# Attention scores computed in pairs of heads on two row tiles, with the masks of the maximum pass added by VectorE

## The chip, the cores and the metric

The kernel runs on one core of a Trainium2 chip. The metric is the device time of one execution in microseconds (us); the median of three runs is 4098.8 us. The work goes to five engines with queues of their own: TensorE for matrix products (PE; its weight loads are listed apart as PEld), VectorE (DVE), ScalarE (ACT), GpSimd (POOL) and SyncE (SP, which issues transfers here). TensorE writes into PSUM, which has eight banks of 512 fp32 columns on 128 partitions; VectorE and ScalarE read them out.

## What is computed

Two layers over x of 16 sequences, 512 tokens, 128 channels. Each layer normalises the tokens, takes a branch `s` and a gate `g` from them, and adds their product. In layer 0 the branch is a recurrent time mix, and the gate comes from dense attention with a feed-forward part plus a mixture of 8 experts; in layer 1 the branch is attention, and the gate comes from 16 experts. The part that the change touches is the causal softmax attention in both layers, with 16 heads of 8 dimensions in layer 0 and 8 heads of 4 dimensions (three of a score, one of an added term) in layer 1:

```
scores = q @ k.T (scaled)                       # 512 x 512 per head
scores = where(causal, scores, -inf)
attn   = softmax(scores, axis=-1)
out    = attn @ v
...
x = x + s * silu(g)                             # per layer
```

## The kernel before

One sequence ("row" of the batch) at a time goes through a pipeline of stages. `front` (lines 128 to 138) is transposition, router, queries and keys, experts, and the **maximum pass** of the attention; `back` (lines 142 to 166) is the **exponential pass** of the row before, its values, and the rest up to the output. A loop runs `next` of row i+2, `front` of row i+1 and `back` of row i, with the steps merged into one fixed order by `merged` (line 90) from the shares in `PACE` (line 75). All engines walk through the same merged list, so each engine's order is fixed when the program is built. Two halves of the list matter here. In the first, front steps up to the experts run among the exponential pass (back). In the second, the maximum pass (front) runs among the end of the back part. In layer 0, no expert stands between the maximum steps, only the output projection, the feed-forward part and the transposes of the row before; in layer 1 six experts are spread among them.

Queries and keys are split into three bf16 parts and stacked by transfers over DRAM (line 480) into `Q` and `K`: half of the heads lie from partition 0, the other half from partition 64, each head with 48 rows in layer 0 and 24 in layer 1. The transfers of a row may start only when the last score matmul of the row before has read the stacks, and the first maximum step waits for them (line 606). The maximum pass goes over the heads in blocks of 128 queries: one matmul of the scores (L615) and one of a 128x128 mask through a bf16 identity (L616) into one PSUM bank, which VectorE reduces to a maximum per query (L1070). The maxima, split in three, become three more rows of `Q`, so that the exponential pass gets the scores less the maximum from a matmul of 51 (27) rows (L639); a mask matmul follows each (L641), and ScalarE writes the exponentials from the bank to SBUF (L831). Ten banks make a group of four heads, and `values` (L666) multiplies a group with V. The experts' matmuls are fp32 (L539 for gate, up and weight, L600 for down); so is the feed-forward part of layer 0 (L539 into `back`, L697).

PSUM is handed out in rings: three banks for `front`, three for `back`, one for the experts' sum and one for values (line 317). A use of a bank waits until the use three places before has been read out: `claim` on TensorE, `filled` on the reader. Each line of the ring is one semaphore pair.

## Time and profile before

| | |
|---|---|
| Median of 3 runs (4090.0 to 4110.4) | 4098.8 us |
| Span of the profiled execution, first to last instruction | 4092.1 us |
| TensorE matmuls busy | 3735.8 us, 91% |
| VectorE busy | 2250.6 us, 55% |
| ScalarE busy | 1267.1 us, 31% |
| Maximum pass on TensorE: scores L615, masks L616 | 584.8 us and 396.1 us, 1536 matmuls each |
| Exponential pass on TensorE: scores L639, masks L641 | 522.4 us and 377.1 us, 1536 matmuls each |
| Maxima on VectorE, L1070 | 663.6 us, 1056 instructions |
| Exponentials on ScalarE, L831 | 553.6 us, 960 instructions |

The table is of one profiled execution; its own time has no other record than its span. Busy times are sums of durations, and matmuls of one queue overlap, so the duration of one is longer than its step: the start of one to the start of the next says what it costs. The granted clock of TensorE is given as a share of 2.4 GHz; 0.5 is its lower level, 1.2 GHz. Layer 0 takes the first 2.5 ms of the span, layer 1 the rest.

### The profile page before, as it was taken

Reading aid. Unit: us, or ns where it says so; the run is one execution under the profiler, and the core shown is the slowest. Engines: PE = TensorE matmul, PEld = TensorE weight load, DVE = VectorE, ACT = ScalarE, POOL = GpSimd, SP = SyncE. Lnnn points to the kernel's source line nnn. Section 1 sums busy time; section 2 is a strip of 40 time slices with the busy share of each in tenths; the row PEclk is TensorE's granted clock in tenths of the full one; section 3 lists DMA queues with packets and bytes.
Section 4 is the critical chain, followed back from the end, with each engine's and each line's share of the span. In section 5 each row is a group of like instructions: output and inputs, shape, how many; then the busy total and the mean of one; then the engine's idle time right before and its main releaser. Section 6 shows DMA issues by size and latency. Waiting matters only on the chain. (4 is left out here: it accounts for less than half of the span.)

```text
span 4092.1 us, 45950 instructions
## 1 busy us (share of the span) xinstructions
PE 3735.8 (91%) x14788; PEld 1474.5 (36%) x14788; DVE 2250.6 (55%) x4419; ACT 1267.1 (31%) x2405; POOL 264.2 (6%) x308
## 2 busy tenths in 40 slices
PE   6899899899899898898898985999999999999999
PEld 2333333333333333333333332333333333333333
DVE  5555565555555555555555635555555555555553
ACT  0422431431431432332342341233333333333332
POOL 0110110110110110110110000000000000000000
PEclk7767877867767768777786877999999999999998
DMA  2000000000000000000000002000000000000000
GB/s 65 30 15 18 32 14 18 32 14 18 32 14 18 32 14 24 26 14 24 26 19 20 24 7 53 15 14 15 17 14 14 14 14 16 14 14 14 14 14 13
DMA packets 85796, 83.93 MB, mean 21 GB/s; under 512 B 6636, under 2 KB 79004, under 8 KB 82428
## 3 DMA queue, kind: packets, MB, share of 16 engines
q1 hardware_dynamic: 64724, 71.20, 5.6%
q10 hardware_dynamic: 20968, 11.70, 1.0%
q14 instruction: 82, 0.67, 0.1%
q8 instruction: 22, 0.36, 0.0%
HBM read 57.19 MB, written 25.69 MB: 20 GB/s over the span
## 5 line engine op out<-in xcount | busy, mean ns | idle before, releaser
L1070 DVE TENSOR_REDUCE row_max<-front 128x1 f32<-128x512 f32 (+3 forms) x1056 | 663.6, 641 | 304.6 <-PE front L616 267.0
L615 PE MATMUL front<-k_stack,q_stack 48*128 48x256 bf16 (+7 forms) x1536 | 584.8, 381 | 124.2 <-DMA k_stack<-qk_scratch 121.5
L831 ACT ACTIVATE probs<-back 128x512 f32<-128x512 f32 x960 | 553.6, 596 | 399.2 <-PE back L641 362.1
L639 PE MATMUL back<-q_stack,k_stack 51*128 51x512 bf16 (+7 forms) x1536 | 522.4, 340 | 22.7 <-DVE x_out L1189 13.2
L539 PE MATMUL front<-xnT,we_gate 128*128 128x512 f32 x768 | 478.2, 709 | 0.0
L539 PE MATMUL front<-xnT,we_up 128*128 128x512 f32 x768 | 455.4, 679 | 13.4 <-DVE gated_e L1046 9.4
L600 PE MATMUL experts_sum<-hidden_e,we_down 128*128 128x512 f32 x768 | 456.8, 679 | 4.6 <-DVE hidden_e L1062 4.6
L616 PE MATMUL front<-future_key,identb 128*128 128x128 bf16 x1536 | 396.1, 258 | 0.0
L1046 DVE SCALAR_TENSOR_TENSOR gated_e<-gated_e,front 128x512 f32<-128x512 f32 x192 | 131.5, 685 | 458.9 <-ACT gated_e L778 458.3
L641 PE MATMUL back<-past_query,identb 128*128 128x128 bf16 x1536 | 377.1, 245 | 0.0
L1050 DVE SCALAR_TENSOR_TENSOR gated_e<-gated_e,front 128x512 f32<-128x512 f32 x384 | 264.0, 687 | 186.0 <-PE front L539 138.8
L1062 DVE TENSOR_TENSOR hidden_e<-gated_e,front 128x512 f32<-128x512 f32 x384 | 261.3, 687 | 177.6 <-PE front L539 117.1
L615 PEld LDWEIGHTS front<-k_stack,q_stack 48*128 48x128 bf16 (+1 forms) x1536 | 148.1, 96 | 462.1 <-issue 298.5
L781 ACT ACTIVATE gated_e<-front 128x512 f32<-128x512 f32 x192 | 114.9, 598 | 563.5 <-PE front L539 563.1
L639 PEld LDWEIGHTS back<-q_stack,k_stack 51*128 51x128 bf16 (+1 forms) x1536 | 144.5, 94 | 360.3 <-issue 236.1
L616 PEld LDWEIGHTS front<-future_key,identb 128*128 128x128 bf16 x1536 | 153.6, 100 | 332.9 <-issue 267.9
L539 PEld LDWEIGHTS front<-xnT,we_up 128*128 128x128 f32 x768 | 166.7, 219 | 245.5 <-issue 202.4
L641 PEld LDWEIGHTS back<-past_query,identb 128*128 128x128 bf16 x1536 | 150.1, 98 | 277.8 <-issue 220.5
L666 PE MATMUL values_bank<-probs,v 128*32 128x512 f32 (+3 forms) x3072 | 247.0, 464 | 0.0
L789 ACT ACTIVATE hidden_f<-back 128x512 f32<-128x512 f32 x64 | 38.2, 597 | 571.8 <-PE back L539 571.8
L539 PE MATMUL back<-hT,w 128*128 128x512 f32 x256 | 210.7, 972 | 0.7 <-ACT hT L753 0.7
L778 ACT ACTIVATE gated_e<-front 128x512 f32<-128x512 f32 x192 | 114.7, 597 | 223.5 <-PE front L539 223.5
(176 smaller groups left out, 3231.5 us busy)
## 6 DMA issues: line engine op xcount, KB each, us to landing
qk_scratch<-parts SPq DMA_DIRECT2D x32, 384.0 KB, 2.9
q_stack<-qk_scratch SPq DMA_DIRECT2D x32, 192.0 KB
k_stack<-qk_scratch SPq DMA_DIRECT2D x32, 192.0 KB
x_in<-in_x SPq DMA_DIRECT2D x16, 256.0 KB, 18.8
q_stack<-qk_scratch SPq DMA_DIRECT2D x32, 128.0 KB
k_stack<-qk_scratch SPq DMA_DIRECT2D x32, 128.0 KB
x_res<-in_x SPq DMA_DIRECT2D x16, 256.0 KB, 3.5
between<-x_out ACTq DMA_DIRECT2D x16, 256.0 KB, 3.9
```

Of the source, the lines that this page charges most:

```text
L539: pe.matmul(slot.tile[0:rows, :], w, src, start=True, stop=True).then_inc(slot.full, 1)
L600: pe.matmul(SUM.tile[:], we_down[:, e, :], hidden_e[:, e % 2, :], start=(e == 0), stop=last)\
L615: pe.matmul(slot.tile[:, c0:c0 + keys], q, k, start=True, stop=False)
L616: mm = pe.matmul(slot.tile[:, c0 + i * P:c0 + keys], identb[:], future_key[:], start=False, stop=True)
L639: pe.matmul(dst, K[p0:p0 + rows, j, kb * P:(kb + 1) * P], Q[p0:p0 + rows, j, kb * P:T], start=True, stop=False)
L641: return pe.matmul(dst[:, 0:P], identb[:], past_query[:], start=False, stop=True)
L666: mm = pe.matmul(OUT.tile[32 * c:32 * c + 32, kb * P:T], V[:, kb, 4 * g + c, :], src, start=(kb == 0), stop=(kb == 2), skip_group_check=True)
L831: act.activation(probs[:, g % 2, u, :], slot.tile[:], ACT.Exp).then_inc(slot.taken, 1)
L1046: dve.scalar_tensor_tensor(out=t, in0=t, scalar=1.0, in1=gate_slot.tile[:], op0=ALU.add, op1=ALU.mult).then_inc(gate_slot.taken, 1)
L1050: dve.scalar_tensor_tensor(out=t, in0=t, scalar=0.5 if e < by_tanh else 1.0, in1=up.tile[:], op0=ALU.mult, op1=ALU.mult).then_inc(up.taken, 1)
L1062: dve.tensor_tensor(hidden_e[:, e % 2, :], gated_e[:, e % LEAD[layer], :], weight.tile[:], ALU.mult)\
L1070: dve.tensor_reduce(row_max[:, i, h0:h0 + heads], src[:, :, 0:(i + 1) * P], AX.X, ALU.max)\
```

## The change

The heads are laid out so that even heads lie in the lower half of the stacks (partitions 0 to 63) and odd heads in the upper (64 to 127). A step of the maximum or the exponential pass now takes **a pair of banks**, one for an even head and one for an odd one, claims both, and issues the matmuls of the two in turn, so that neighbours use different row tiles and different banks.

The maximum pass has no mask matmul any more. VectorE's reduction (L1070) becomes a `tensor_tensor_reduce` per head, which adds the mask from SBUF (`future_key`, now fp32 and 512 wide, zero but for the last 128 columns), writes the sum as bf16 to a scratch tile `scanned`, and gives the maximum. It is built as two instructions, the pass over the columns and a read of the result. Where one reduction took two or four heads, there are now two or four such passes.

The masks of the exponential pass stay on TensorE, but each is cut into slices of 64 contraction rows (layer 0) or 32 (layer 1), so that it uses the same kind of row tile as the score matmul before it; one slice covers both masks of a bank where there are two.

```diff
-def max_units(heads):
+def max_pairs(heads):
     out = []
     for i, n in ((3, 1), (2, 1), (1, 2), (0, 4)):
-        out += [(i, h, n) for h in range(0, heads, n)]
+        out += [(i, j, n) for j in range(0, heads // 2, n)]
...
+def score_pieces(q, side):
+    if q == 4:
+        return [(0, side, 2), (256, 2 + side, 2)]
+    c = 2 * (q // 2) + side
+    return [(0, c, 0)] if q % 2 == 0 else [(0, c, 1), (384, c, 3)]
...
-         "stacks": 1.5, "v": 9, "max": 6, "max_split": 1.4, "max_rows": 10, "rwkv_proj": 46.8, "max_load": 5,
-         "exp": 9, "values": 30, "turn": 10, "attnT": 15, "oproj": 60, "hT": 45, "ffn": 15, "ffn_down": 9,
+         "stacks": 1.5, "v": 9, "max": 12, "max_split": 1.4, "max_rows": 10, "rwkv_proj": 46.8, "max_load": 5,
+         "exp": 18, "values": 30, "turn": 10, "attnT": 15, "oproj": 60, "hT": 45, "ffn": 15, "ffn_down": 9,
...
-            back_a += [("exp", g, u) for u in range(5)]
+            back_a += [("exp", g, q) for q in range(3)]
...
-            back_a += [("exp", g, u) for u in range(5, 10)]
+            back_a += [("exp", g, q) for q in range(3, 5)]
...
+    SPAN = (64, 32)[layer]
...
-                        src = max_dram.rearrange("(s h) t -> s h t", s=PARTS)[:, half * J:(half + 1) * J, :]
+                        src = max_dram.rearrange("(s j two) t -> two s j t", s=PARTS, two=2)[half, :, 0:J, :]
...
+                def masks(slots_of, mask, columns, count):
+                    for part in range(P // SPAN):
+                        for side in range(2):
+                            p0 = 64 * side
+                            rhs = mask[p0:p0 + SPAN, part:part + 1, :]
+                            if count > 1:
+                                rhs = rhs.to_broadcast([SPAN, count, P])
+                            mm = pe.matmul(columns(slots_of[side].tile), ident_rows[p0:p0 + SPAN, part, :], rhs,
+                                           start=False, stop=part == P // SPAN - 1, skip_group_check=True)
+                            if part == P // SPAN - 1:
+                                mm.then_inc(slots_of[side].full, 1)
...
-                    slot = front[("max", n)]
-                    slot.claim(pe, row, ("max", n))
-                    keys = (i + 1) * P
+                    pair = [front[("max", n, side)] for side in range(2)]
+                    for side in range(2):
+                        pair[side].claim(pe, row, ("max", n, side))
+                    keys, wide = (i + 1) * P, T // count
                     for c in range(count):
-                        p0, j, c0 = 64 * ((h0 + c) // J), (h0 + c) % J, c * (T // count)
-                        q = Q[p0:p0 + COPIES * D, j, i * P:(i + 1) * P]
-                        k = K[p0:p0 + COPIES * D, j, 0:keys]
-                        pe.matmul(slot.tile[:, c0:c0 + keys], q, k, start=True, stop=False)
-                        mm = pe.matmul(slot.tile[:, c0 + i * P:c0 + keys], identb[:], future_key[:],
-                                       start=False, stop=True)
-                    mm.then_inc(slot.full, 1)
+                        for side in range(2):
+                            p0 = 64 * side
+                            q = Q[p0:p0 + COPIES * D, j0 + c, i * P:(i + 1) * P]
+                            k = K[p0:p0 + COPIES * D, j0 + c, 0:keys]
+                            mm = pe.matmul(pair[side].tile[:, c * wide:c * wide + keys], q, k, start=True, stop=True)
+                            if c == count - 1:
+                                mm.then_inc(pair[side].full, 1)
...
+                    pair = [back[("exp", g, q, side)] for side in range(2)]
+                    for side in range(2):
+                        pair[side].claim(pe, row, ("exp", g, q, side))
+                    count = len(score_pieces(q, 0))
+                    for n in range(count):
+                        for side in range(2):
+                            c0, c, kb = score_pieces(q, side)[n]
+                            p0, j = 64 * side, 2 * g + c // 2
+                            rows = COPIES * D + PARTS
+                            pe.matmul(pair[side].tile[:, c0:c0 + T - kb * P], K[p0:p0 + rows, j, kb * P:(kb + 1) * P],
+                                      Q[p0:p0 + rows, j, kb * P:T], start=n == 0, stop=False, skip_group_check=True)
+                    step = 4 if count == 1 else 2 if q == 4 else 3
+                    masks(pair, past_query,
+                          lambda tile: tile[:].rearrange("p (b k) -> p b k", k=P)[:, 0:NB:step, :], count)
...
-                    i, h0, heads = max_units(H)[n]
-                    slot = front[("max", n)]
-                    slot.filled(dve, row, ("max", n))
-                    src = slot.tile[:].rearrange("p (c k) -> p c k", c=heads)
-                    dve.tensor_reduce(row_max[:, i, h0:h0 + heads], src[:, :, 0:(i + 1) * P], AX.X, ALU.max)\
-                        .then_inc(slot.taken, 1)
+                    i, j0, count = max_pairs(H)[n]
+                    for side in range(2):
+                        use = ("max", n, side)
+                        front[use].filled(dve, row, use)
+                        if n:
+                            front[("max", n - 1, side)].drawn(dve, row, ("max", n - 1, side))
+                        stand(dve)
+                        src = front[use].tile[:].rearrange("p (c k) -> p c k", c=count)
+                        keys = (i + 1) * P
+                        for c in range(count):
+                            h = 2 * (j0 + c) + side
+                            last = dve.tensor_tensor_reduce(scanned[:, side, c * (T // count):c * (T // count) + keys],
+                                                            src[:, c, 0:keys], future_key[:, T - keys:], 1.0, NEG,
+                                                            ALU.add, ALU.max, row_max[:, i, h:h + 1])
+                        last.then_inc(front[use].taken, 1)
```

In the program as built, `front0` to `front2` and `back0` to `back2` are the banks of the two rings (the last figure is the layer), and a wait on `..._taken` is a claim. On TensorE at the start of the maximum pass of layer 0, before:

```order
L615 MATMUL front0_0<-k_stack_0,q_stack_0 128x512 [waits front0_taken_0]
L616 MATMUL front0_0<-future_key_0,identb_0 128x128
L615 MATMUL front1_0<-k_stack_0,q_stack_0 128x512 [waits front1_taken_0]
L616 MATMUL front1_0<-future_key_0,identb_0 128x128
L615 MATMUL front2_0<-k_stack_0,q_stack_0 128x512 [waits front2_taken_0]
```

and now, at the same place:

```order
L656 MATMUL front0_0<-k_stack_0,q_stack_0 128x512 [waits front1_taken_0,front0_taken_0]
L656 MATMUL front1_0<-k_stack_0,q_stack_0 128x512
L54 REGISTER_ALU [waits front2_taken_0]
L656 MATMUL front2_0<-k_stack_0,q_stack_0 128x512 [waits front0_taken_0]
L656 MATMUL front0_0<-k_stack_0,q_stack_0 128x512
```

The mask matmuls are gone, and a step waits for two banks of the three instead of one. On VectorE at the same place, before and then now (ISA is the new pass, and the row after it the read of its result):

```order
L1070 TENSOR_REDUCE row_max_0<-front0_0 128x1 [waits front0_full_0]
L1070 TENSOR_REDUCE row_max_0<-front1_0 128x1 [waits front1_full_0]
L1070 TENSOR_REDUCE row_max_0<-front2_0 128x1 [waits front2_full_0]
L58 REGISTER_ALU
L1070 TENSOR_REDUCE row_max_0<-front0_0 128x1 [waits front0_full_0]
```

```order
L1115 ISA scanned_0,row_max_0<-front0_0,future_key_0 128x512 [waits front0_full_0]
L1115 ISA row_max_0 128x1
L1115 ISA scanned_0,row_max_0<-front1_0,future_key_0 128x512 [waits front1_full_0]
L1115 ISA row_max_0 128x1
L62 REGISTER_ALU [waits front2_full_0]
L1115 ISA scanned_0,row_max_0<-front2_0,future_key_0 128x512 [waits front0_taken_0]
```

Each reduction has become two instructions, and the pass waits, besides for its bank, for VectorE's own pass of the pair before. On TensorE in the exponential pass of layer 0, the first group after an expert's gate and up, before:

```order
L539 MATMUL front2_0<-xnT_0,we_up_0 128x512 [waits front2_taken_0]
L54 REGISTER_ALU
L639 MATMUL back1_0<-q_stack_0,k_stack_0 128x512 [waits back1_taken_0]
L641 MATMUL back1_0<-past_query_0,identb_0 128x128
L639 MATMUL back2_0<-q_stack_0,k_stack_0 128x384 [waits back2_taken_0]
L641 MATMUL back2_0<-past_query_0,identb_0 128x128
L639 MATMUL back2_0<-q_stack_0,k_stack_0 128x128
L641 MATMUL back2_0<-past_query_0,identb_0 128x128
```

and now:

```order
L565 MATMUL front2_0<-xnT_0,we_up_0 128x512 [waits front2_taken_0]
L54 REGISTER_ALU
L686 MATMUL back1_0<-q_stack_0,k_stack_0 128x384 [waits back2_taken_0,back1_taken_0]
L686 MATMUL back2_0<-q_stack_0,k_stack_0 128x384
L686 MATMUL back1_0<-q_stack_0,k_stack_0 128x128
L686 MATMUL back2_0<-q_stack_0,k_stack_0 128x128
L637 MATMUL back1_0<-past_query_0,ident_rows_0 128x2x128
L637 MATMUL back2_0<-past_query_0,ident_rows_0 128x2x128
L637 MATMUL back1_0<-past_query_0,ident_rows_0 128x2x128
L637 MATMUL back2_0<-past_query_0,ident_rows_0 128x2x128
```

Scores and masks no longer alternate: the scores of two banks come first, then the slices of their masks. The steps between which the passes stand (experts, values, transposes) keep their order.

## Rows read from the trace of the kernel before

**Rows 1.** The page: span, and busy time, share and instructions of each engine.

```profile
span 4092.1 us, 45950 instructions
PE 3735.8 (91%) x14788; PEld 1474.5 (36%) x14788; DVE 2250.6 (55%) x4419; ACT 1267.1 (31%) x2405; POOL 264.2 (6%) x308
```

**Rows 2.** Windows: stretch, length, busy (instructions) of PE, PEld, DVE, ACT, POOL; clock; DMA.

```profile
1027.10:1088.00 60.90, 57.67 (x249) 23.16 (x250) 32.64 (x63) 34.27 (x65) 11.85 (x11) 0.78 0.07 22
1088.00:1105.00 17.00, 16.21 (x111) 7.38 (x109) 9.43 (x14) 6.36 (x16) 1.22 (x2) 1.00 0.26 86
1105.00:1113.00 8.00, 0.06 (x2) 0.02 (x1) 3.56 (x8) 0.00 (x0) 0.00 (x0) 0.75 0.12 48
1113.00:1168.00 55.00, 55.00 (x153) 18.87 (x153) 30.14 (x47) 2.98 (x5) 0.00 (x0) 0.54 0.00 0
2968.00:3001.30 33.30, 30.58 (x123) 12.21 (x121) 16.83 (x42) 17.57 (x30) 0.00 (x0) 0.83 0.03 6
...
3022.70:3054.40 31.70, 31.56 (x118) 12.52 (x117) 21.52 (x36) 6.06 (x9) 0.00 (x0) 1.00 0.03 8
```

**Rows 3.** Timeline of PE, maximum pass of layer 0: start, duration, line, tiles, idle before.

```profile
1112.98 0.60 PE L615 MATMUL front<-k_stack,q_stack 48*128 48x512 bf16 x1 [7.94 <-DMA k_stack<-qk_scratch]
1113.52 0.29 PE L616 MATMUL front<-future_key,identb 128*128 128x128 bf16 x1
1113.74 0.60 PE L615 MATMUL front<-k_stack,q_stack 48*128 48x512 bf16 x1
...
1131.08 3.73 PE L539 MATMUL back<-hT,w 128*128 128x512 f32 x4
```

**Rows 4.** Timeline of PE, exponential pass of layer 0 at clock 1.00.

```profile
1082.46 0.33 PE L639 MATMUL back<-q_stack,k_stack 51*128 51x384 bf16 x1
...
1083.21 0.39 PE L639 MATMUL back<-q_stack,k_stack 51*128 51x512 bf16 x1
1083.53 0.23 PE L641 MATMUL back<-past_query,identb 128*128 128x128 bf16 x1
1083.69 0.33 PE L639 MATMUL back<-q_stack,k_stack 51*128 51x384 bf16 x1
```

**Rows 5.** Timeline of PE, where an expert's weights stand beside a score matmul.

```profile
1062.34 0.39 PE L539 MATMUL front<-weightT,pick 48*128 48x512 bf16 x1 [0.83 <-ACT weightT L753]
1062.35 0.39 PE L639 MATMUL back<-q_stack,k_stack 51*128 51x512 bf16 x1
1062.57 0.38 PE L539 MATMUL front<-weightT,pick 48*128 48x512 bf16 x1
1062.88 0.23 PE L641 MATMUL back<-past_query,identb 128*128 128x128 bf16 x1
```

**Rows 6.** Timeline of PE, layer 1: seven narrow matmuls, each with its own weight load.

```profile
3088.15 0.33 PE L577 MATMUL front<-firstb,onesb 128*128 128x32 bf16 x7
```

**Rows 7.** Groups of DVE by shape: busy, mean ns, idle before; then two timeline rows.

```profile
L1070 DVE TENSOR_REDUCE row_max<-front 128x1 f32<-128x512 f32 x384 | 259.3, 689 | 117.4 <-PE front L616 101.3
L1070 DVE TENSOR_REDUCE row_max<-front 128x1 f32<-128x384 f32 x384 | 207.4, 555 | 44.9 <-PE front L616 27.5
L1112 DVE TENSOR_TENSOR attn<-back,rsum 128x256 f32<-128x256 f32 x32 | 13.6, 424 | 1.1
...
L1125 DVE SCALAR_TENSOR_TENSOR expo<-o_all,decay 128x512 f32<-128x512 f32 x16 | 12.0, 752 | 0.6
...
1023.66 1.13 DVE L1086 SCALAR_TENSOR_TENSOR tok_a<-back,rms,norms 128x128 f32<-128x128 f32 x4 [1.07 <-POOL rms L879]
...
3032.14 1.28 DVE L1070 TENSOR_REDUCE row_max<-front 128x1 f32<-128x512 f32 x2
```

**Rows 8.** Timeline of ACT: a read of an accumulator, the next pass; five exponentials.

```profile
1021.10 0.20 ACT L812 ACTIVATION_READ_ACCUMULATOR sq<-back 128x1 f32 x1
1021.19 0.27 ACT L812 ACTIVATE sq<-back 128x128 f32<-128x128 f32 x1
...
1048.40 3.06 ACT L831 ACTIVATE probs<-back 128x512 f32<-128x512 f32 x5 [1.48 <-PE back L641]
```

More of the change, by code:

```diff
@@ L134, in plan_of @@
     rest = units(maxima_from, maxima_to)
-    front_b += spread(rest, [("max", n) for n in range(len(max_units(heads)))]) + [("max_split",)]
+    front_b += spread(rest, [("max", n) for n in range(len(max_pairs(heads)))]) + [("max_split",)]
     last_units = units(maxima_to, experts)
@@ L414, in build_layer @@
         wide_room = probs[:].rearrange("p g u t -> p (g u t)")
-        narrow = [(future_key[:], wide_room[:, 0:P]), (past_query[:], wide_room[:, P:2 * P]),
-                  (earlier[:], wide_room[:, 2 * P:3 * P]),
-                  (pick[:].rearrange("p e n -> p (e n)"), wide_room[0:48, 4 * P:20 * P])]
-        for (_, wide), src in zip(narrow, ("future_key", "past_query", "earlier", "pick")):
+        narrow = [(earlier[:], wide_room[:, 0:P]),
+                  (pick[:].rearrange("p e n -> p (e n)"), wide_room[0:48, 20 * P:36 * P])]
+        for (_, wide), src in zip(narrow, ("earlier", "pick")):
             load(wide, a[src])
+        for n, (dst, src) in enumerate(((past_query, "past_query"), (ident_rows, "ident"))):
+            at = (4 + 4 * n) * P
+            wide = wide_room[:, at:at + (P // SPAN) * P]
+            for p0 in range(0, P, SPAN):
+                load(wide[p0:p0 + SPAN].rearrange("p (s n) -> p s n", n=P), a[src].rearrange("(s p) n -> p s n", p=SPAN))
+            narrow.append((dst[:].rearrange("p s n -> p (s n)"), wide))
+        load(future_key[:, T - P:], a["future_key"])
         load(ident[:], a["ident"])
@@ L467, in stacks @@
                     sp.wait_ge(parts_stored, row * 32 + 32)
[L469 removed]
+                    last = ("exp", G - 1, 4, 1)
                     later(row, sp, back[last].full, (row - 1) * back[last].per_row + back[last].uses.index(last) + 1)
@@ L631, in experts_tokens @@
                     transpose_blocks("experts_tok", lambda i: expertsT[:, i * P:(i + 1) * P])
-                def scores(g, u):
-                    def piece(dst, h, kb):
-                        p0, j = 64 * (h // J), h % J
-                        rows = COPIES * D + PARTS
-                        pe.matmul(dst, K[p0:p0 + rows, j, kb * P:(kb + 1) * P], Q[p0:p0 + rows, j, kb * P:T],
-                                  start=True, stop=False)
-                        return pe.matmul(dst[:, 0:P], identb[:], past_query[:], start=False, stop=True)
-                    if (g, u) == (0, 0):
-                        pe.wait_ge(max_loaded, row * 32 + 32)
-                    slot = back[("exp", g, u)]
-                    slot.claim(pe, row, ("exp", g, u))
-                    if u < 8 and u % 2 == 0:
-                        mm = piece(slot.tile[:], 4 * g + u // 2, 0)
-                    elif u < 8:
-                        piece(slot.tile[:, 0:384], 4 * g + u // 2, 1)
-                        mm = piece(slot.tile[:, 384:512], 4 * g + u // 2, 3)
-                    else:
-                        for c in range(2):
-                            mm = piece(slot.tile[:, 256 * c:256 * c + 256], 4 * g + 2 * (u - 8) + c, 2)
-                    mm.then_inc(slot.full, 1)
@@ L657, in values @@
                 def values(g):
-                    back[("exp", g, 9)].drawn(pe, row, ("exp", g, 9))
+                    back[("exp", g, 4, 1)].drawn(pe, row, ("exp", g, 4, 1))
                     OUT.claim(pe, row, ("values", g))
@@ L823, in experts_tokens, with exponentials @@
                         act.activation(gate_tanh[:], slot.tile[:], ACT.Tanh, scale=0.5).then_inc(gate_ready, 1)
-                def exponentials(g, u):
-                    if u == 0 and g >= 2:
+                def exponentials(g, q):
+                    if q == 0 and g >= 2:
                         OUT.filled(act, row, ("values", g - 2))
-                    slot = back[("exp", g, u)]
-                    slot.filled(act, row, ("exp", g, u))
-                    act.activation(probs[:, g % 2, u, :], slot.tile[:], ACT.Exp).then_inc(slot.taken, 1)
+                    for side in range(2):
+                        use = ("exp", g, q, side)
+                        back[use].filled(act, row, use)
+                        act.activation(probs[:, g % 2, 2 * q + side, :], back[use].tile[:], ACT.Exp)\
+                            .then_inc(back[use].taken, 1)
                 def state_exponentials():
```

50 lines of the change are left out of this document (30 added, 20 removed).

## Prediction

> **What bounds the kernel now.** I read the page first, then windows by stage, then the timeline of each stage. The page [rows 1] has TensorE busy for 91% of 4092.1 us, VectorE for 55%, ScalarE for 31%: TensorE sets the end, but only where nobody keeps it waiting. The windows of one layer-0 row and one layer-1 row [rows 2] show four stretches in which the change works. The first row is the exponential pass of layer 0 (60.9 us, clock 0.78), the fourth its maximum pass (55.0 us, TensorE busy in all of it, VectorE in 30.1), the fifth and the last the two passes of layer 1 (33.3 and 31.7 us). Between the two of layer 0 stands a gap of 8 us: TensorE does nothing while the stacks come third row of [rows 2], and the first maximum matmul then waits 7.94 us for a DMA [rows 3].
>
> In the maximum pass a 48x512 score starts at 1112.98, its mask at 1113.52, the next score at 1113.74 [rows 3]: 0.76 us for a bank, at the lower clock level (1.2 GHz; the stretch has 0.54 of 2.4 GHz). 512 columns at 1.2 GHz are 0.43 us and 128 are 0.11, so each step holds 0.11 us that is not columns. In the exponential pass at full clock the same remainder is there: 1083.21 to 1083.53 to 1083.69 [rows 4] are 0.32 and 0.16, where the columns are 0.21 and 0.05. It is the weight load, which isn't hidden when a 48- or 51-row matmul and a 128-row one follow each other. Two rows show what hides it. Seven narrow 128-row matmuls, each with weights of its own, take 0.33 us together [rows 6]. And a 48-row matmul on the lower rows and a score from partition 64 start 0.01 us apart, 1062.34 and 1062.35, and run side by side; the next step of 48 rows starts 0.22 later, while the 128-row mask waits till 1062.88 [rows 5]. So both claims of the change, row tiles that overlap and weight loads that hide, have a precedent in this trace.
>
> **Exponential pass, layer 0.** A pair of banks costs now, at full clock: 2 x (0.32 + 0.16) = 0.96 where a bank holds one head; 2 x 0.75 = 1.50 with a piece of 384 and one of 128 (1082.46 to 1083.21 [rows 4]); about 1.5 with two of 256 by the same sums. The mean over the five pairs of a group is 1.28. Afterwards the two halves run side by side. A pair costs one exposed load, the columns of one bank's scores, and two slices of mask columns: 0.11 + 0.21 + 2 x 0.053 = 0.42; 0.11 + 0.21 + 2 x 0.107 = 0.53 for the others; mean 0.49. That is 0.79 saved, but only while ScalarE keeps up. It needs 3.06 us for five banks [rows 8], 0.61 each, so 1.23 per pair. With three banks in the ring and a pair claiming two, the second of two pairs that stand together waits for it, and saves 1.28 - 1.23 = 0.05. A row has 20 pairs. The order puts them between experts, values and other steps. I count three at the start, where the router's chain is later anyway, and 17 behind them in 11 sets; the first of each set finds its banks free. 11 x 0.79 + 6 x 0.05 = 9.0, and I take **-9 us a row**, with bounds of -5 (half of the firsts find ScalarE still at the set before) and -14 (the 17 pairs save 0.79 each). The stacks' transfers are released by the last score of this pass, so the gap behind it moves along and the whole gain counts.
>
> **Maximum pass, layer 0.** TensorE's part shrinks most. It now spends 16 x (0.76 + 0.65 + 0.54 + 0.44) = 38 us on scores and masks (the first from rows 3, the others with 384, 256 and 128 columns at 1.2 GHz and 0.11 for each load), and 17 on the feed-forward work between them, as four bursts of 3.73 [rows 3] and shorter ones. Without masks and with halves side by side the 38 become about 11. By TensorE alone the stretch would lose 27 us.
>
> It can't, since VectorE is next. A reduction of 512 columns takes 689 ns, of 384 555 ns [rows 7]; two in a row take 1.28 last row of [rows 7], so one step is 0.59 and some 0.09 overlaps. The trace has no tensor_tensor_reduce. The nearest rows are an SBUF pass with two tensor operands (752 ns for 512 columns, and 1.13 for four of 128 [rows 7]) and an addition from PSUM (424 ns for 256, [rows 7], about what a reduction of 256 takes by the line through 689 and 555). So I price the pass like a reduction. Its read of the result I price by ScalarE's: 0.09 us from its start to that of the next pass [rows 8]. Pass and read make 0.69, 0.555, 0.42 and 0.35 (the last is (1.13 - 0.09) / 4 and the read) for the four widths: 16 x 2.01 = 32.2 us a row, where the reductions now take 24.2. Bounds for the read: nothing, and 0.2 (its whole duration [rows 8], no overlap).
>
> Next the ring. A pair claims two of three banks, so its matmuls wait until VectorE is through with the first bank of the pair before, and VectorE waits for the second pass of that pair or for the fill, whichever is later. One period is a pass 0.69, two hand-offs of 0.05, a fill of 0.1 + 0.6 (the 0.60 of rows 3, at the lower clock): 1.5 us for 512, likewise 1.3 for 384; where several heads share a bank VectorE alone counts, 4 x 0.42 + 0.04 = 1.72 and 8 x 0.35 = 2.8. In all 8 x 1.5 + 8 x 1.3 + 4 x 1.72 + 2 x 2.8 = 35 us. During a burst VectorE has a pair's passes left to do (about 1.4 us), so four bursts add 2.3 each, the short ones 1.5 together: 46 us in place of 55. I take **-8 a row**; bounds -3 (all 17 us of bursts uncovered: 52) and -17 (VectorE alone: 32.2 and the 5.9 that it does beside: 38).
>
> What the row shows here is that the reader of PSUM is the next bound. The Trainium skill (TensorEngine Tiling (Array Packing), PSUM Bottleneck) says the same against this change: tiling speeds up TensorE, not the evacuation of PSUM. By TensorE alone the pass would give -27, by the rule -8 to -17.
>
> **Layer 1.** Four slices of mask instead of two: a pair costs 0.11 + 0.21 + 0.21 = 0.53 for 0.96, and 0.75 for 1.5. Seven of ten pairs are first in their set: four gain 0.43, three 0.75, together 4.0; three seconds gain at most 0.27 each. I take **-4 a row** (-2 to -7). In the maximum pass VectorE was busy for 21.5 of 31.7 us last row of [rows 2], 12.1 of it reductions. With 16.1 for the passes it comes to 25.5, plus a third of its old idle time of 10.2, about 28.8: **-3 a row**, bounds -6 (no idle) and +4 (all of it stays).
>
> **What costs nothing.** The 1536 masks that leave the maximum passes are in the sums. The loads of the maxima into Q are read in shorter pieces; the stretch that holds such transfers moves data for 7% of the time first row of [rows 2], and they end before the next pass begins. The claims of two banks add a wait on TensorE; behind it stands the pair itself and then an expert or a burst, which is in the sum above. VectorE's wait for its own pass of the pair before is met when it arrives, the queue being in order.
>
> **Sum.** (9 + 8 + 4 + 3) x 16 = 384 us off 4092.1 is 3708. The median is 6.7 above the profiled span, so 3715. The four lower bounds together give -96, the upper ones -704; neither is likely as a whole.
>
> **Rivals.**
> 1. *The clock of the maximum pass stays up.* It is 0.75 in the gap and 0.54 behind it [rows 2], and bursts at full clock would take 1.9, not 3.73. Then pairs and bursts lose 11 more a row: 384 + 176 = 560, about 3540. Against it: the gap stays, and less work stands behind it.
> 2. *The read of the result isn't hidden.* 0.18 more per pass; layer 0 loses 64 x 0.18, less some idle time, 10, layer 1 4.5: 14.5 x 16 = 230 back, 3945.
> 3. *The clock falls elsewhere.* TensorE would then wait in a stretch that has 1.00 now last row of [rows 2]. Of its 31.6 us there 12.9 are scores and masks (8 heads x 1.61 at full clock), 18.7 experts. At 1.2 GHz these are 37, with 6 for scores 43, 14 above my 28.8; x 16 that is 224: 3940. For it: 0.54 stands behind a stretch in which TensorE waited.
> 4. *The halves don't overlap*, and only the masks go: half of the gain at best, about 184: 3910. Rows 5 speak against it.
> 5. *Slower: the pass with two tensor operands runs at half speed.* Then every head costs 1.33 us more over its four widths; layer 0's stretch grows by 21 and its row by 4 net of the gains, layer 1 by 10.7 and 4 net: 8 x 16 = 128, about 4225. It decides from 384 / 1536 = 0.25 us per pass. Against it stands the SBUF pass with two operands: 752 ns for 512 columns [rows 7], 9% above the reduction, not twice. The Trainium skill (Vector Engine (DVE) Microarchitecture Reference, Points that are easy to get wrong) says that the scalar-tensor-tensor form halves its throughput with two sources in SBUF that are not bf16; by that rule the 752 would be over 1100, which this trace denies, and here one source is in PSUM.
>
> **How the numbers follow.** Forecast 0.60; rival 1 0.11, rival 2 0.11, rival 3 0.07, rival 4 0.04, rival 5 0.07. The likeliest time is 3715. With one term of the forecast at its bound, the time lies between 3570 (9 more a row in layer 0's maximum pass) and 3830 (7 less in layer 1's); for 8 in 10 the range takes in rivals 1 to 4: 3530 to 3950. This kernel's measurement tells about 0.5% from nothing, 20 us. Faster by more: all but rival 5 and 0.01 of the others at their worst, 0.92; within: 0.02; slower: 0.06 of rival 5's 0.07.
>
> **What would show it.** In the profile after: score matmuls of a pair that start 0.01 us apart, and mask slices that step by about 0.05 (one head) or 0.11 us (two); a pass on VectorE near 0.69 us for 512 columns, its read 0.1 from the next; TensorE's idle time in the maximum pass ended by VectorE, where none was before; the two passes of a layer-0 row some 17 us shorter together. I am wrong in the pass if it takes over 0.8 us for 512 columns, in the ring if VectorE idles for more than 10 us in that stretch, and in the exponential pass if ScalarE is idle between two pairs of a set.

## The result, and the profile after

The changed kernel takes 3729.6 us (median of four runs, 3717.2 to 3737.4). The kernel before took 4094.4 us, the median of the four runs that it is compared with; the ratio is 0.911, with a 95% interval of 0.908 to 0.915. The forecast was 3715. The profiled execution has a span of 3715.4 us where it was 4092.1. From the page after, the lines that answer to [rows 1] and the two groups of the maximum pass:

```profile
span 3715.4 us, 48548 instructions
PE 2837.6 (76%) x14276; PEld 1151.3 (31%) x14276; DVE 2269.6 (61%) x6437; ACT 1229.2 (33%) x2406; POOL 265.6 (7%) x308
...
L1115 DVE CUSTOM_DVE_ANT_0 scanned<-front,future_key 128x256 bf16<-128x256 f32 (+3 forms) x1536 | 673.1, 487 | 193.8 <-PE front L656 184.7
...
L656 PE MATMUL front<-k_stack,q_stack 48*128 48x256 bf16 (+7 forms) x1536 | 243.7, 363 | 418.1 <-DVE row_max L1115 254.8
```

TensorE lost 898 us of busy time, but the span lost only 377: TensorE now idles, and 255 us of that ends with VectorE's maxima. VectorE has 19 us more to do than before. Windows of the changed kernel for the stretches of [rows 2] (a row of layer 0: maximum pass, what stands between, exponential pass; a row of layer 1: exponential pass, maximum pass with its experts):

```profile
971.10:1012.60 41.50, 25.58 (x88) 8.70 (x89) 30.05 (x131) 2.98 (x5) 0.00 (x0) 0.67 0.00 0
1012.60:1026.25 13.65, 10.94 (x41) 5.21 (x39) 8.94 (x28) 5.10 (x15) 2.52 (x4) 1.00 0.03 8
1026.25:1074.00 47.75, 36.90 (x260) 16.24 (x262) 30.58 (x60) 31.44 (x62) 11.84 (x11) 0.86 0.09 28
2652.50:2677.20 24.70, 19.55 (x146) 8.45 (x147) 15.07 (x35) 13.60 (x25) 0.00 (x0) 0.81 0.03 8
2699.40:2725.20 25.80, 22.29 (x81) 7.74 (x80) 18.99 (x59) 5.46 (x8) 0.00 (x0) 1.00 0.00 0
```

The maximum pass of layer 0 went from 55.0 to 41.5 us, and its clock from 0.54 to 0.67; its exponential pass from some 60 to 47.75. One row can mislead, though, so here are sums over all rows, from the start of the first matmul of one pass to that of the next (worked out from the starts in both traces):

| us, all rows | before | after | difference | forecast |
|---|---|---|---|---|
| layer 0, maximum pass to exponential pass (16) | 1019 | 882 | -137 | -128 |
| layer 0, exponential pass to next maximum pass (15) | 1284 | 1121 | -163 | -135 |
| layer 1, maximum pass to exponential pass (16) | 768 | 733 | -35 | -48 |
| layer 1, exponential pass to next maximum pass (15) | 756 | 715 | -41 | -60 |

Now the steps themselves. The timeline of TensorE in layer 0's exponential pass after, two pairs that stand alone:

```profile
1051.86 0.39 PE L686 MATMUL back<-q_stack,k_stack 51*128 51x512 bf16 x2
1052.08 0.28 PE L637 MATMUL back<-past_query,ident_rows 64*128 64x128 bf16 x4
1052.29 0.40 PE L557 MATMUL front<-identb,w_parts 128*48 128x128 bf16 x4
...
1060.02 0.39 PE L686 MATMUL back<-q_stack,k_stack 51*128 51x384 bf16 x4
1060.25 0.38 PE L637 MATMUL back<-past_query,ident_rows 64*128 64x256 bf16 x4
1060.56 1.12 PE L565 MATMUL front<-xnT,we_gate 128*128 128x512 f32 x2
```

Two scores of 512 columns take 0.39 us together, what one took in [rows 4]. The pair costs 1052.29 - 1051.86 = 0.43 us, the other 0.54; worked out were 0.42 and 0.53, and before it was 0.96 and 1.50. The timeline of VectorE and TensorE in the maximum pass of layer 0 after:

```profile
973.56 0.69 DVE L1115 CUSTOM_DVE_ANT_0 scanned<-front,future_key 128x512 bf16<-128x512 f32 x1 [0.33 <-PE front L656]
974.18 0.08 DVE L1115 DVE_READ_ACCUMULATOR2_ANT row_max<- 128x1 f32 x1
974.18 0.69 DVE L1115 CUSTOM_DVE_ANT_0 scanned<-front,future_key 128x512 bf16<-128x512 f32 x1
974.41 0.61 PE L656 MATMUL front<-k_stack,q_stack 48*128 48x512 bf16 x2 [1.12 <-DVE row_max L1115]
974.79 0.08 DVE L1115 DVE_READ_ACCUMULATOR2_ANT row_max<- 128x1 f32 x1
975.21 0.69 DVE L1115 CUSTOM_DVE_ANT_0 scanned<-front,future_key 128x512 bf16<-128x512 f32 x1 [0.34 <-PE front L656]
```

A pass is 0.69 us long, as its price was. Its read starts with the next pass and costs next to nothing: 973.56 to 974.18 is 0.62 a step, against 0.59 of the reduction. The pair comes round every 975.21 - 973.56 = 1.65 us, 1.5 were worked out: TensorE starts on the next pair 0.23 after VectorE has begun its second pass (974.41 - 974.18), and VectorE stands 0.34 behind that second pass until the new scores are there.

### The profile page after: what moved, and what is told of

It reads as the page before. It is cut to its first block and busy times, and to the rows that moved or that the text cites. A ratio compares the mean times of both kernels' runs of the same rounds, so it can differ in the third digit from the quotient of the medians.

```text
span 3715.4 us, 48548 instructions
## 1 busy us (share of the span) xinstructions
PE 2837.6 (76%) x14276; PEld 1151.3 (31%) x14276; DVE 2269.6 (61%) x6437; ACT 1229.2 (33%) x2406; POOL 265.6 (7%) x308
## 5 line engine op out<-in xcount | busy, mean ns | idle before, releaser
L1115 DVE CUSTOM_DVE_ANT_0 scanned<-front,future_key 128x256 bf16<-128x256 f32 (+3 forms) x1536 | 673.1, 487 | 193.8 <-PE front L656 184.7
L867 ACT ACTIVATE probs<-back 128x512 f32<-128x512 f32 x960 | 521.3, 596 | 313.7 <-PE back L637 308.9
L656 PE MATMUL front<-k_stack,q_stack 48*128 48x256 bf16 (+7 forms) x1536 | 243.7, 363 | 418.1 <-DVE row_max L1115 254.8
L565 PE MATMUL front<-xnT,we_up 128*128 128x512 f32 x768 | 420.8, 631 | 27.9 <-DVE row_max L1115 13.7
L686 PE MATMUL back<-q_stack,k_stack 51*128 51x384 bf16 (+7 forms) x1536 | 221.9, 339 | 184.4 <-ACT probs L867 150.3
L656 PEld LDWEIGHTS front<-k_stack,q_stack 48*128 48x128 bf16 (+1 forms) x1536 | 70.7, 97 | 699.8 <-issue 428.6
L637 PE MATMUL back<-past_query,ident_rows 64*128 64x128 bf16 (+3 forms) x2560 | 238.2, 283 | 0.0
L565 PE MATMUL front<-weightT,pick 48*128 48x512 bf16 x384 | 152.9, 418 | 43.2 <-ACT weightT L788 24.5
L686 PEld LDWEIGHTS back<-q_stack,k_stack 51*128 51x128 bf16 (+1 forms) x1536 | 59.9, 96 | 394.8 <-issue 248.3
L565 PEld LDWEIGHTS front<-xnT,we_gate 128*128 128x128 f32 x768 | 134.3, 203 | 137.2 <-issue 95.6
```

The source lines that it names most:

```text
L565: pe.matmul(slot.tile[0:rows, :], w, src, start=True, stop=True).then_inc(slot.full, 1)
L637: mm = pe.matmul(columns(slots_of[side].tile), ident_rows[p0:p0 + SPAN, part, :], rhs, start=False, stop=part == P // SPAN - 1, skip_group ...
L656: mm = pe.matmul(pair[side].tile[:, c * wide:c * wide + keys], q, k, start=True, stop=True)
L686: pe.matmul(pair[side].tile[:, c0:c0 + T - kb * P], K[p0:p0 + rows, j, kb * P:(kb + 1) * P], Q[p0:p0 + rows, j, kb * P:T], start=n == 0, s ...
L867: act.activation(probs[:, g % 2, 2 * q + side, :], back[use].tile[:], ACT.Exp)\
L1115: last = dve.tensor_tensor_reduce(scanned[:, side, c * (T // count):c * (T // count) + keys], src[:, c, 0:keys], future_key[:, T - keys:], ...
```

## Experiments

My theory was the sum of the prediction: a shorter pair in the exponential pass, VectorE and the ring of three in the maximum pass. Each experiment is the changed kernel with one edit. Times are medians; the kernel before took 4088.7, 4088.2 and 4090.0 us beside the three groups of runs. The changed kernel was not run again beside them, so its 3729.6 comes from its own group; differences of some 10 us from it mean little.

**Each half of the change alone.** `max_only` keeps the old exponential pass:

```diff
-                    masks(pair, past_query, ...)
+                    for side in range(2):
+                        pair[side].claim(pe, row, ("exp", g, q, side))
+                        for c0, c, kb in score_pieces(q, side):
+                            pe.matmul(dst, K[...], Q[...], start=True, stop=False)
+                            mm = pe.matmul(dst[:, 0:P], identb[:], past_whole[:], start=False, stop=True)
+                        mm.then_inc(pair[side].full, 1)
```

> The new maximum pass with the old form of the exponential pass: bank by bank, each score followed by a mask of 128 rows. By the trace after, the stretch from the first exponential matmul to the next maximum pass is shorter by 163 us in layer 0 and 41 in layer 1, all rows together. If the two parts of the change add up, these 204 come back on 3730: about 3930. If the shorter maximum pass owes part of its gain to the exponential pass before it (transfers that start sooner, a clock that stays up), more comes back: 4000 and over. If the exponential pass is bound by ScalarE whatever the matmuls do, little comes back: under 3800.

`exp_only` keeps the old maximum pass:

```diff
-                    pair = [front[("max", n, side)] for side in range(2)]
+                    slot = front[("max", n)]
...
+                        pe.matmul(slot.tile[:, c0:c0 + keys], q, k, start=True, stop=False)
+                        mm = pe.matmul(slot.tile[:, c0 + i * P:c0 + keys], identb[:], future_whole[:], start=False, stop=True)
...
+                    dve.tensor_reduce(dst, src[:, :, 0:(i + 1) * P], AX.X, ALU.max).then_inc(slot.taken, 1)
```

> The new exponential pass with the old form of the maximum pass: one bank a step, a mask matmul of 128 rows behind each score, one reduction on VectorE for a bank. If the parts add up, the 137 us of layer 0 and 35 of layer 1 that the stretch from the maximum pass to the exponential pass lost come back on 3730: about 3900. If the masks on VectorE gain nothing by themselves: 3730 to 3760.

Measured were 3871.9 and 3820.5 us. So the maximum pass alone gains 217, the exponential pass alone 268, together 485, where both in one kernel gain 359. The parts don't add up: less came back than the 3930 and 3900 that a plain sum gives, and more than the lowest branch of either expectation. A window of `exp_only` (maximum pass of layer 0, old form), one of `max_only` (exponential pass of layer 0, old form), and those of before for the same work:

```profile
1005.38:1052.85 47.47, 47.41 (x151) 17.22 (x151) 29.53 (x47) 2.99 (x5) 0.00 (x0) 0.66 0.00 0
```

```profile
1073.96:1129.03 55.07, 52.23 (x244) 21.81 (x245) 31.27 (x62) 32.90 (x63) 11.87 (x11) 0.85 0.08 24
```

```profile
1112.99:1167.75 54.76, 54.76 (x151) 18.70 (x151) 30.14 (x47) 2.98 (x5) 0.00 (x0) 0.54 0.00 0
1180.57:1239.99 59.42, 56.05 (x244) 22.21 (x245) 32.59 (x63) 33.21 (x63) 11.85 (x11) 0.77 0.07 22
```

The same 151 matmuls of the old maximum pass take 47.5 us instead of 54.8, with TensorE as busy as before, at a granted clock of 0.66 instead of 0.54. The old form of the exponential pass takes 55.1 instead of 59.4 at 0.85 instead of 0.77 (it has six banks ahead of the middle of a group and four behind, instead of five and five, so that pair is not as clean). Each half of the change goes with a higher clock in the stretch of the other. Summed over rows that is 52 and 63 us of layer 0, and these 115 are most of the 126 by which the two gains taken alone exceed the 359 of both together. With both halves in, the maximum pass goes by VectorE, and a faster clock there has little left to give: up to the exponential pass it takes 873 us over all rows in `max_only` and 882 with both.

So what a half is worth depends on which goes first. In layer 0 the exponential pass gains 158 us alone and 100 on top of the new maximum pass; the maximum pass gains 146 alone and 85 on top of the new exponential pass. In layer 1 it is the other way: the exponential pass alone gains 60 us, just what was forecast, and the new maximum pass takes 19 of it back. It costs the old form of that pass 19 as well (756 to 775 in `max_only`), with a mean clock in the pass of 0.71 instead of 0.81.

**The halves side by side.** In `one_half` the heads of a pair lie on the same 64 rows, so that their matmuls run one after the other; the weight loads stay of one kind:

```diff
-    c = 2 * (q // 2) + side
+    c = q // 2 + 2 * side
...
-                            p0, j = 64 * side, 2 * g + c // 2
+                            p0, j = 64 * (c % 2), 2 * g + c // 2
...
-                            p0 = 64 * side
+                            half, at = places(H, j0, count, side)
+                            p0 = 64 * half
```

> As after, but the two heads of a pair lie on the same half of the rows (16 of 20 pairs of the exponential pass of layer 0, 8 of 10 in layer 1, all pairs of the maximum pass but the last of layer 1), so that neighbours can't run side by side while their weight loads stay of one kind. If the halves overlap and TensorE is waited for: 6 us a row in the maximum pass of layer 0 (8 x 0.43 + 8 x 0.32 at 1.2 GHz), 4 in its exponential pass (11 first pairs x 0.37), 2 and 3 in layer 1: 15 x 16 = 240 more, 3970. If the gain is only the hidden weight loads and the masks that are gone: 3730.

Measured: 4094.7 us, ratio to before 1.001 (0.998 to 1.005). All of the gain is gone, 365 us where I expected 240. At full clock a pair of 512 columns now goes like this:

```profile
1316.27 0.60 PE L694 MATMUL back<-q_stack,k_stack 51*128 51x512 bf16 x2
1316.71 0.39 PE L644 MATMUL back<-past_query,ident_rows 64*128 64x128 bf16 x4
```

The two scores take 0.44 us where they took 0.22 (1051.86 to 1052.08 above), twice the columns of one and no more, so exposed weight loads are not what `one_half` pays for. Windows of `one_half`, a maximum and an exponential pass of layer 0 and an exponential pass of layer 1:

```profile
1226.24:1266.84 40.60, 30.24 (x84) 8.48 (x84) 27.97 (x112) 2.39 (x4) 0.00 (x0) 0.63 0.00 0
1284.05:1341.73 57.68, 48.46 (x257) 21.83 (x259) 31.71 (x62) 31.86 (x62) 11.94 (x11) 0.77 0.07 23
3019.70:3050.70 31.00, 26.37 (x143) 12.87 (x143) 14.79 (x35) 13.67 (x25) 0.00 (x0) 0.75 0.03 6
```

The maximum pass of layer 0 loses little (61 us over all rows, where I had 96): the first bank of a pair is filled as soon as before, and the second while VectorE reads the first. The exponential pass loses 10 us a row against the 47.75 above, not 4. One reason is that the second pair of a set pays too. With three banks its matmuls start only when ScalarE has read the first bank of the pair before, so that a longer fill makes ScalarE wait, which I had left out. The second pair of a row on ScalarE, in the changed kernel and then in `one_half`:

```profile
1030.61 1.08 ACT L867 ACTIVATE probs<-back 128x512 f32<-128x512 f32 x2 [0.52 <-PE back L637]
```

```profile
1289.09 1.08 ACT L875 ACTIVATE probs<-back 128x512 f32<-128x512 f32 x2 [1.16 <-PE back L644]
```

Between exponentials that follow each other, ScalarE waits 3.2 us a row in the changed kernel and 8.1 in `one_half` (worked out from the starts and ends in both traces), which is some five of the ten. The clock is lower as well, 0.77 for 0.86, and a slower fill is part of those waits too; the two were not separated. In layer 1 the exponential pass loses 102 us over all rows and the maximum pass 33, where I had some 80 for both.

**Slices against whole masks.** `whole_masks` puts one 128-row mask behind the scores of each bank, after both scores:

```diff
-                    masks(pair, past_query, ..., count)
+                    for side in range(2):
+                        pe.matmul(dst, identb[:], rhs, start=False, stop=True, skip_group_check=True)\
+                            .then_inc(pair[side].full, 1)
```

> As after, but the masks of the exponential pass are two matmuls of 128 rows behind the scores of a pair instead of 4 or 8 slices. The columns take the same time in layer 0 (2 x 128 in a row against 2 slices side by side) and half in layer 1; two switches of kind expose 0.11 us each where one was. If weight loads are the price of a switch and first pairs count: 11 x 0.11 x 16 = 20 us more in layer 0, nothing in layer 1, 3750. If the slices save nothing: 3730 or, by layer 1, 3720. If each whole mask stalls as before: 0.16 x 2 more a pair, 3800.

Measured: 3669.7 us, 60 less than the change, though 20 more were expected. In layer 0 nothing moved (1123 us against 1121 from the exponential to the maximum pass, all rows); layer 1 went from 715 to 663. The second pair of a row of layer 1, in the changed kernel and then in `whole_masks`:

```profile
2841.37 0.39 PE L686 MATMUL back<-q_stack,k_stack 27*128 27x384 bf16 x4 [0.69 <-ACT probs L867]
2841.60 0.60 PE L637 MATMUL back<-past_query,ident_rows 32*128 32x256 bf16 x8
2842.13 1.12 PE L565 MATMUL front<-xnT,we_gate 128*128 128x512 f32 x2
```

```profile
2823.38 0.39 PE L689 MATMUL back<-q_stack,k_stack 27*128 27x384 bf16 x4 [0.63 <-ACT probs L875]
2823.70 0.39 PE L697 MATMUL back<-past_whole,identb 128*128 128x256 bf16 x2
2823.93 1.02 PE L568 MATMUL front<-xnT,we_gate 128*128 128x512 f32 x2
```

0.76 us against 0.55. Four slices of 256 columns, side by side, take as long as four whole masks would; there are only two. And the switch of kind that whole masks cost ahead of them (0.32 from scores to mask instead of 0.23) is saved behind them, since the expert's matmul is of 128 rows as well. I had counted the switch in and forgotten the switch out. By these rows the pairs explain 6 x 0.21 us a row, and with an estimate of 0.10 for each of the four pairs of single masks 1.7, 25 in all, half of the 52. Some 20 more come behind the last exponential matmul, where nothing was changed: there the mean clock is 0.94 instead of 0.90. Why it is higher stays open.

**VectorE's masks.** `max_masks_pe` leaves the masks of the maximum pass on TensorE, in slices, with the plain reduction:

```diff
-                            last = dve.tensor_tensor_reduce(scanned[...], src[:, c, 0:keys], future_key[:, T - keys:], ...)
+                        dve.tensor_reduce(dst, src[:, :, 0:(i + 1) * P], AX.X, ALU.max).then_inc(front[use].taken, 1)
...
+                    masks(pair, future_rows,
+                          lambda tile: tile[:].rearrange("p (c k) -> p c k", c=count)[:, :, i * P:keys], count)
```

> As after, but the masks of the maximum pass stay on TensorE, in slices of 64 (32) rows like those of the exponential pass, and VectorE reduces a bank with one plain reduction. If VectorE and the ring set the pace: its work per row of layer 0 falls from 26.5 us (steps 0.62, 0.48, 0.35, 0.21) to 24.2, and each pair's fill grows by two slices, 0.21 us at 1.2 GHz for 512 columns: about 1 to 2 us a row more, 3730 to 3770. If what counts is the masks that TensorE no longer does (64 x 0.22 = 14 us a row of layer 0): 3950.

Measured: 3736.1 us (3735.3 to 3738.0), the same as the change. Its timeline of the maximum pass of layer 0:

```profile
971.70 0.61 PE L657 MATMUL front<-k_stack,q_stack 48*128 48x512 bf16 x2 [0.75 <-DVE row_max L1112]
972.10 0.42 PE L638 MATMUL front<-future_rows,ident_rows 64*128 64x128 bf16 x4
972.56 1.29 DVE L1112 TENSOR_REDUCE row_max<-front 128x1 f32<-128x512 f32 x2 [0.32 <-PE front L638]
973.39 0.61 PE L657 MATMUL front<-k_stack,q_stack 48*128 48x512 bf16 x2 [0.88 <-DVE row_max L1112]
973.77 0.45 PE L638 MATMUL front<-future_rows,ident_rows 64*128 64x128 bf16 x4
974.22 1.29 DVE L1112 TENSOR_REDUCE row_max<-front 128x1 f32<-128x512 f32 x2 [0.38 <-PE front L638]
```

A pair every 1.66 us, as with the masks on VectorE (1.65). So the part of the change that moves the masks to VectorE is worth nothing in the whole: in the maximum pass of layer 0 TensorE has idle time to add them in. The whole hides two opposite parts, though. From the maximum to the exponential pass of layer 0 this kernel takes 867 us over all rows where the change takes 882, while layer 1 takes 26 us more (14 in the stretch from the maximum pass, 12 in that from the exponential pass).

**The ring.** `late_claim` claims the second bank of a pair behind the matmuls of the first:

```diff
-                    for side in range(2):
-                        pair[side].claim(pe, row, ("max", n, side))
-                    for c in range(count):
-                        for side in range(2):
+                    for side in range(2):
+                        pair[side].claim(pe, row, ("max", n, side))
+                        for c in range(count):
```

> As after, but in the maximum pass the second bank of a pair is claimed behind the matmuls of the first, so that the first is filled while VectorE still reads the pair before; the two no longer start together. If the ring of three is what holds the pass (VectorE idle 0.34 of 1.65 us in each pair of 512 columns): 16 pairs x 0.33 is 5 us a row of layer 0, 1 in layer 1, 16 x 6 = 96 less, about 3635. If the two halves side by side are what fills the banks in time: 0.43 more for a pair, 3780.

Measured: 3617.7 us, 112 less than the change; 95 of it between the maximum and the exponential pass of layer 0. Its timeline of VectorE there:

```profile
946.94 0.69 DVE L1113 CUSTOM_DVE_ANT_0 scanned<-front,future_key 128x512 bf16<-128x512 f32 x1
947.55 0.08 DVE L1113 DVE_READ_ACCUMULATOR2_ANT row_max<- 128x1 f32 x1
947.55 0.69 DVE L1113 CUSTOM_DVE_ANT_0 scanned<-front,future_key 128x512 bf16<-128x512 f32 x1
948.16 0.08 DVE L1113 DVE_READ_ACCUMULATOR2_ANT row_max<- 128x1 f32 x1
948.16 0.69 DVE L1113 CUSTOM_DVE_ANT_0 scanned<-front,future_key 128x512 bf16<-128x512 f32 x1
```

The gap of 0.34 is gone; passes follow each other at 0.61. The claim of two banks at once held the pass, and in it two matmuls side by side are worth less than a bank filled ahead.

**The load of the maxima.** `flat_load` lets the maxima stand by halves, so that their load is contiguous again:

```diff
-                            h = 2 * (j0 + c) + side
+                            h = side * J + j0 + c
...
-                        src = max_dram.rearrange("(s j two) t -> two s j t", s=PARTS, two=2)[half, :, 0:J, :]
+                        src = max_dram.rearrange("(s h) t -> s h t", s=PARTS)[:, half * J:(half + 1) * J, :]
```

> As after, but the maxima stand by halves in the rows that go to DRAM, so that their load into Q reads 8 KB in a piece again instead of 1 KB. If that load is late (TensorE waited 2.02 us for it ahead of the exponential pass where it waited 0.93 for a bank before): 1.1 us a row in layer 0 and as much in layer 1, 35 less, 3695. If the load hides as the prediction had it: 3730.

Measured: 3723.1 us (3716.1 to 3727.2), 6.5 less, within the scatter. The queue of SP and the first exponential matmul of a row in the changed kernel, then both in `flat_load`:

```profile
1022.20 1.49 SPq L516 DMA_DIRECT2D q_stack<-max_scratch  x2
...
1026.25 0.39 PE L686 MATMUL back<-q_stack,k_stack 51*128 51x512 bf16 x2 [2.02 <-DMA q_stack<-max_scratch]
```

```profile
1027.44 0.55 SPq L516 DMA_DIRECT2D q_stack<-max_scratch  x2
...
1030.60 0.39 PE L686 MATMUL back<-q_stack,k_stack 51*128 51x512 bf16 x2 [1.12 <-DVE x_out L1236]
```

Issuing the two loads of layer 0 takes 1.49 us in short pieces (24 of 1 KB for a load), 0.55 in long ones (3 of 8 KB). Short pieces alone are not slow: layer 1, with 12 of 1 KB for a load, has 0.57. In layer 0 the exponential pass then starts 0.9 us sooner after TensorE's last matmul, in layer 1 the loads are issued 10 us ahead either way. So the wait is real, 14 us over all rows at most; that the kernel gains by its end is not shown. The stretch up to the exponential pass of layer 0 is 10 us shorter over all rows, the one behind it 15 longer.

**Together.** `late_flat` joins `late_claim` and `flat_load`; `late_whole` joins `late_claim` and `whole_masks`, and `late_whole_flat` all three.

> late_claim and flat_load together. If both mechanisms hold and don't overlap: 96 and 35 off 3730, about 3600. If the claims hold the pass and the load hides: 3635. If neither: 3730 to 3780.

> late_claim and whole_masks together. late_claim took 94 us out of the stretch from the maximum pass of layer 0 to its exponential pass; whole_masks 52 out of the exponential pass of layer 1. They lie in different layers: if that is what they gain by, the sum holds and 3730 - 112 - 60 gives 3558. If whole_masks gains by a clock that late_claim also lifts, less: 3590 to 3610.

> late_whole and flat_load together. In flat_load the second load of the maxima is issued 0.28 us behind the first instead of 0.78, and TensorE starts layer 0's exponential pass 0.9 us sooner after its last matmul; in layer 1 the load had long landed. 0.9 x 16 = 14 less than late_whole if nothing takes it back, the same if the clock behind it moves as it did in flat_load alone (7 of 14 were seen, within the scatter of the runs).

Measured: 3612.0, 3553.8 and 3560.6 us. `late_whole` has what its parts promised (3558): ratio to before 0.870 (0.865 to 0.875), 176 us better than the change. The contiguous load adds nothing that can be told from scatter (3551.6 to 3575.0 without it, 3550.7 to 3576.8 with it).

## Why the prediction was right

**The pairs of the exponential pass.** Right to 0.01 us each at full clock, 0.43 and 0.54; the two scores start within 0.01 us of each other, and slices step by 0.05 or 0.11, as I had said. The term came out larger all the same, 10.9 us a row of layer 0 instead of 9 (163 / 15), and not by the sum that I had made. The clock went from 0.77 to 0.86 in that stretch, and in `max_only`, with 0.85, the old form is 63 us faster too; the pairs take off 100 more, 6.7 a row, less than my 9. My sign of being wrong here was met as well: ScalarE does idle between two pairs of a set, 0.52 us in the row shown, 3.2 a row in all, where I had it busy throughout.

**The maximum pass of layer 0.** 8.6 a row instead of 8 (137 / 16), by errors that cancel. VectorE's price was too high: four steps of 0.62, 0.48, 0.35 and 0.21 make 1.66 a head, I had 2.01, since I let the read cost 0.09 and priced the pass over 128 columns too high. The period of a pair was too low, 1.65 measured for my 1.5. Here my sign was met too: VectorE idles for 11.5 us of that stretch (41.50 - 30.05), more than the 10 that I had set. The step that I had wrong is the wait for the ring, and `late_claim` shows what it costs. And the row of 55 us that I took is not all rows: 11 of the 16 are like it, but the first takes 38.0 and four others 42.8 to 45.5. A window of before, the same pass three rows in:

```profile
511.80:554.60 42.80, 42.68 (x151) 16.30 (x151) 29.53 (x47) 2.98 (x5) 0.00 (x0) 0.76 0.00 0
```

The clock was up in these four, 0.70 to 0.76 instead of 0.54, so they had 9 to 12 us less to give. My term rests on one row. In that kind of row the pass gains 13.5 (55.0 to 41.5), or 12.4 up to the exponential pass, more than I gave it.

**Layer 1.** 2.2 and 2.7 a row instead of 3 and 4. The prices held (0.76 worked out as 0.75), but the exponential pass varies between rows now: a row takes 92.3 to 97.6 us, with a clock of 0.69 to 0.83 in the exponential pass, where all but the first two took 99.0 at 0.81. That is a small case of rival 3, in another stretch than I named: the maximum pass kept 1.00. `exp_only`, with the old maximum pass, has the 4 a row that I forecast.

**What I let cost nothing.** The load of the maxima did not hide in layer 0: 0.9 us a row.

**Rivals.** Rival 1 came in part: the clock of the maximum pass is 0.67 in the row shown, and its bursts take 1.98 to 3.59 us rather than 3.73. Rival 2 fell, the read is hidden. Rival 5 fell: 689 ns for 512 columns with two tensor operands, as long as the reduction. The Trainium skill (Vector Engine (DVE) Microarchitecture Reference, Points that are easy to get wrong) says that a scalar-tensor-tensor pass with two sources in SBUF that are not bf16 has half the throughput. This pass has one source in PSUM, and neither its 0.69 us nor the 752 ns of [rows 7], which has both in SBUF, shows a halving. Rival 4 did not happen, but `one_half` shows that its price was wrong: without overlap not half of the gain is left, but none. The Trainium skill (TensorEngine Tiling (Array Packing), PSUM Bottleneck) says that tiling speeds up TensorE but not the evacuation of PSUM. The trace agrees: VectorE's passes take 673.1 us where the reductions took 663.6, and 255 us of TensorE's idle time ends with VectorE's maxima, where [rows 7] has VectorE waiting for TensorE.

So the forecast is 15 us off, but layer 0 gave 300 where the table's forecast has 263, layer 1 76 where it has 108, and the clock, which is in none of the terms, gave part of it in layer 0 and took some back in layer 1. The two mechanisms were right, overlapping halves and VectorE as the next bound; that the total came so near is in part luck.

## What to carry to other kernels

When two edits shorten neighbouring stretches, look at the granted clock of each: part of what one gains may lie in the stretch of the other, and then both together give less than the sum of what each gives alone. Where a step claims two banks of three, write down who waits between one bank's release and the next fill; claiming a bank only when its own matmul is due gained almost a third as much here as the whole change (112 us). Count a switch between kinds of weight loads in both directions, and take more than one row as a sample before you call it typical.

## What the runs showed that I had not expected

The read of VectorE's result starts as the next pass does and adds 0.02 to 0.03 us to a step, not the 0.09 that ScalarE's read had led me to. The old maximum pass, with TensorE busy throughout, takes 54.8, 47.5 or 42.8 us for the same 151 matmuls, at a granted clock of 0.54, 0.66 and 0.76; in the 47.5 only the exponential pass ahead of it and the layout of the heads had been changed.
